# VectorE work put in pieces between the two steps on a tile's activations, with two reorderings at the ends of a four-layer mixture kernel

**Profile.** How to read it: one execution, slowest core, us unless ns; L and a number is a source line. 1 busy time by engine, 2 the same in 40 slices (tenths; PEclk the granted TensorE clock), 3 DMA queues, 4 the chain that set the end, 5 groups by cost and what they waited for, 6 DMA issues and landing times.

```text
span 968.2 us, 12285 instructions
## 1 busy us (share of the span) xinstructions
PE 960.2 (99%) x4232; PEld 788.0 (81%) x4232; DVE 671.3 (69%) x1010; ACT 532.3 (55%) x875; POOL 0.2 (0%) x4
## 2 busy tenths in 40 slices
PE   9999999999999999999999999999999999999998
PEld 8888888788777887887888888878888888788886
DVE  6887877777887657766666666765566667666655
ACT  6555555545666665555654554556545545565543
POOL 0000000000000000000000000000000000000000
PEclk9999999999999999999999999999999999999999
DMA  9622222223774431262413322534232235252201
GB/s 343 222 94 84 80 95 74 93 99 118 278 270 170 175 131 33 98 238 100 161 68 120 99 88 98 195 131 147 82 106 81 96 120 196 88 176 97 67 32 44
DMA packets 29629, 123.10 MB, mean 127 GB/s; under 512 B 4352, under 2 KB 5248, under 8 KB 29568
## 3 DMA queue, kind: packets, MB, share of 16 engines
q1 hardware_dynamic: 26256, 110.48, 32.5%
q10 hardware_dynamic: 3312, 11.85, 3.4%
HBM read 108.68 MB, written 13.63 MB: 126 GB/s over the span
## 4 chain that ended last, share of the span: by engine, by line
PE 87%; DVE 7%; ACT 3%; issue 2%; ACTq 1%; SPq 1%; DMA 1%; DVEq 0%
PE ps_first L469 7%; PE ps_first L470 7%; PE ps_first L471 7%; PE ps_second L469 6%; PE ps_second L470 6%; PE ps_second L471 6%; PE ps_out L469 6%; PE ps_out L471 6%; PE ps_out L470 6%; PE ps_mix L469 5%; PE ps_mix L471 5%; PE ps_mix L470 5%; PE ps_first L595 3%; PE ps_first L597 3%; PE ps_first L596 3%; DVE ring_lo L1149 2%
## 5 line engine op out<-in xcount | busy, mean ns | idle before, releaser
L991 ACT ACTIVATE hidden_hi<-hidden 128x512 fp32r<-128x512 f32 x160 | 101.2, 632 | 262.4 <-DVE hidden L1301 199.5
L1149 DVE TENSOR_TENSOR hidden_lo<-hidden,hidden_hi 128x512 fp32r<-128x512 f32 x224 | 154.5, 691 | 123.7 <-ACT hidden_hi L991 119.8
L1149 DVE TENSOR_TENSOR ring_lo<-raw,ring_hi 128x768 fp32r<-128x768 f32 (+1 forms) x162 | 153.3, 947 | 13.8 <-ACT ring_hi L878 9.1
L1301 DVE SCALAR_TENSOR_TENSOR hidden<-ps_second,top_w,gated 128x512 f32<-128x512 f32 x128 | 95.7, 748 | 55.2 <-PE ps_second L471 54.0
L878 ACT ACTIVATE ring_hi<-raw 128x768 fp32r<-128x768 f32 x159 | 132.2, 831 | 0.0
L980 ACT ACTIVATE gated<-ps_first 128x512 f32<-128x512 f32 x128 | 75.7, 592 | 50.8 <-PE ps_first L471 46.4
L469 PE MATMUL ps_first<-xs_hi,ring_hi 128*128 128x512 f32 x222 | 86.7, 390 | 0.1
L470 PE MATMUL ps_first<-xs_lo,ring_hi 128*128 128x512 f32 x222 | 86.4, 389 | 0.0
L471 PE MATMUL ps_first<-xs_hi,ring_lo 128*128 128x512 f32 x222 | 86.4, 389 | 0.0
L471 PE MATMUL ps_second<-xs_hi,ring_lo 128*128 128x512 f32 x222 | 86.4, 389 | 0.0
L470 PE MATMUL ps_second<-xs_lo,ring_hi 128*128 128x512 f32 x222 | 86.4, 389 | 0.0
(11 more groups left out here) (216 smaller groups left out, 1937.5 us busy)
## 6 DMA issues: line engine op xcount, KB each, us to landing
raw<-geglu_w_in SPq DMA_DIRECT2D x64, 768.0 KB, 4.3
sides<-sides_kept SPq DMA_DIRECT2D x30, 896.0 KB, 4.6
raw<-swiglu_w_in SPq DMA_DIRECT2D x15, 768.0 KB, 4.6
downs<-downs_kept SPq DMA_DIRECT2D x30, 256.0 KB, 4.6
sides_kept<-sides ACTq DMA_DIRECT2D x8, 896.0 KB, 3.6
out<-x SPq DMA_DIRECT2D x7, 512.0 KB, 4.7
x<-x_in SPq DMA_DIRECT2D x1, 2560.0 KB, 15.1
raw<-shared_w_in ACTq DMA_DIRECT2D x6, 384.0 KB, 6.4
```

What stands on the lines that cost most here:

```text
L991: act.activation(hidden_hi[:, j % 2, :], hidden[:, j % 2, :], ACT.Copy).then_inc(hid_hi_done, 1)
L1149: return dve.tensor_tensor(out_lo, whole, hi.bitcast(F32), ALU.subtract)
L1301: last = dve.scalar_tensor_tensor(out=to, in0=second, scalar=top_w[:, b, k:k + 1], in1=gate, op0=ALU.mult, op1=ALU.mult)
```

**Old kernel.**

| what | value |
|---|---|
| time before, median of 3 (lowest to highest) | 969.87 us (969.83 to 969.98) |
| the profiled execution's own time | 970.01 us |
| its span in the trace | 968.2 us |
| PE busy | 960.2 us (99%), 4232 matmuls |
| DVE busy | 671.3 us (69%) |
| ACT busy | 532.3 us (55%) |
| chain that ended last, by engine | PE 87%, DVE 7%, ACT 3%, issue 2% |
| granted TensorE clock | full in all 40 slices |

**Computes.**

```python
# x: (8, 512, 256), cond: (8, 8)
x = x + einsum('bnt,bot->bno', x, einsum('bg,got->bot', cond, W0 * mask)) + b0      # mixed linear
e = argmax(cond)                                                                     # one expert of 8, 512 wide
x = x + (silu(x @ Wu[e].T + bu[e]) * (x @ Wg[e].T + bg[e])) @ Wd[e].T + bd[e]        # SwiGLU
w, sel = two largest of softmax(cond), normalised                                    # two experts of 8, 1024 wide
x = x + sum_k w_k * (gelu(x @ G[sel_k]) * (x @ U[sel_k])) @ D[sel_k] \
      + (gelu(x @ Gs) * (x @ Us)) @ Ds                                               # and a shared expert
x = x + x @ W3.T + b3 + 2 * sum_e cond_e * (x @ A_e.T) @ B_e.T                       # low-rank mixture
```

**Patch.** VectorE's extra work in the GEGLU walk (adding a finished sample, rests of the next inputs, sums for the shared expert) is cut in halves; one half stands between `make_hidden` and `split_hidden` of a tile, the other behind it. Ahead of a pair walk that follows own tiles, the down products of the last two own tiles (four halves, before two) are taken into the first pair tile, and the rounding and the rest of the last own tile, with one weight split, move to between that pair tile's own steps on ScalarE and VectorE. A wait for all four prepared differences becomes a wait for each where it is used. In the prologue the first sample's load comes ahead of the last piece of the mixing weights and half of the mask, and the rounding of the second half of the first mixing weights moves from ScalarE to VectorE. At the end, the product of sample 6 is cut after four of its first half's six passes, and its addition stands behind the last sample's split.

```diff
@@ sync, prologue @@
+            for c in range(CT):
+                sp.dma_start(x[:, 0, c, :], x_in[0, :, c, :]).then_inc(x0_landed[c], 16)
             load_mix_w(5)
             load_mask(1)
-            for c in range(CT):
-                sp.dma_start(x[:, 0, c, :], x_in[0, :, c, :]).then_inc(x0_landed[c], 16)
@@ tensor, pair_tile @@
                     if t > 0:
                         pair_down(g - 1, *((1, 0), (1, 1), (0, 0), (0, 1))[n])
-                    elif n < 2:
-                        down_half(GEGLU, prior, TILES[GEGLU] - 1, n)
+                    else:
+                        down_half(GEGLU, prior, TILES[GEGLU] - 2 + n // CT, n % CT)
...
-                    pe.wait_ge(tx_lo_done, 4 * (pair + 1))
...
+                if t == 0:
+                    pe.wait_ge(tx_lo_done, 4 * pair + 1)
@@ tensor, own_walk and end @@
-                        mixed_half(1, LAST - 1, 0)
-                    if j < TILES[GEGLU] - 1 or not shared_follows(b):
+                        mixed_half(1, LAST - 1, 0, range(4))
+                    if j < TILES[GEGLU] - 2 or not shared_follows(b):
                         down_product(GEGLU, b, j)
...
+            mixed_half(1, LAST - 1, 0, range(4, 3 * CT))
             mixed_half(1, LAST - 1, 1)
@@ scalar, pair_tile @@
                 if t > 0:
                     split_pair_hidden(g - 1, 0)
+                else:
+                    split_hidden(GEGLU, prior, TILES[GEGLU] - 1)
 
                 act.wait_ge(p6_done, g + 1)
                 wait(act, pair_lo_done[1], g)
                 keep(hidden[:, 2, :], chain, s2_kept)
+                if t == 0:
+                    split_weights(*ahead(GEGLU, prior, prior % 2, TILES[GEGLU] - 1, 2))
@@ scalar, prologue @@
-            first_mix_w(0)
+            first_mix_w()
             copy_own(2)
-            copy_own(3)
             first_mix_x(0)
             first_mix_x(1)
+            copy_own(3)
             copy_own(4)
             act.wait_ge(first_tile_landed, 16)
             act.activation(ring_hi[:, 0, :], raw_chunk[:, 0, 0:TILE_W], ACT.Copy).then_inc(ring_hi_done, 1)
-            first_mix_w(1)
             first_input(0)
@@ vector, own_walk @@
+                    def half(k):
+                        if j == 0 and b == 0:
+                            add_out_half(SWIGLU, LAST, k)
+                        if j == 0 and b > 1:
+                            add_out_half(GEGLU, mixing, k)
+                        if j == 1 and b > 1:
+                            split_mix_x_half(1, mixing, k)
+                        if j == 2 and b == 2:
+                            add_out_half(GEGLU, 1, k)
+                        if j == 7 and b == 2:
+                            split_mix_x_half(1, 1, k)
+                        if j == INPUT_AT[b] and b != LAST:
+                            split_input_half(GEGLU, b + 1, None, k)
+                        if preparing and i % 2 == 0:
+                            combine_shared(i // 2, k)
+
                     make_hidden(GEGLU, b, j)
+                    half(0)
...
+                    if shared_follows(b) and j == TILES[GEGLU] - 1:
+                        continue
                     split_hidden(GEGLU, b, j)
+                    half(1)
@@ vector, first_mix_w @@
+                if m == 1:
+                    dve.wait_ge(own_first, 4)
+                    dve.tensor_copy(wm_hi[:, :, P:], own_w[:, :, 0, P:]).then_inc(wm_hi_done, 1)
@@ vector, end @@
-            add_mix_half(1, LAST - 1, 0)
             add_out(GEGLU, LAST)
             split_mix_x(1, LAST)
-            add_mix_half(1, LAST - 1, 1)
+            add_mix(1, LAST - 1)
             add_mix(1, LAST)
```

More of the change, by code:

```diff
@@ L61 @@
 KEPT = 2
+TX_MADE = ({3: 0, 6: 1, 9: 2}, {13: 3}, {3: 0, 4: 1, 9: 2, 10: 3})
+TX_ROUNDED = ({3: 0, 6: 1, 9: 2}, {14: 3}, {3: 0, 5: 1, 9: 2, 11: 3})
+TX_SPLIT = ({4: 0, 7: 1, 10: 2}, {15: 3}, {4: 0, 6: 1, 10: 2, 12: 3})
+INPUT_AT = (12, 14) + (8,) * (BATCH - 2)
 def own_index(layer, j):
@@ L81, in shared_follows, with tx_step @@
     return b == 1 or (b > 1 and b % 2 == 0)
+def tx_step(table, b, j):
+    if b > 2 and b % 2:
+        return None
+    return table[min(b, 2)].get(j)
 def mixed_in(b):
@@ L536, in down_product, with mixed_half @@
                     down_half(layer, b, j, m)
-            def mixed_half(layer, b, m):
+            def mixed_half(layer, b, m, passes=range(3 * CT)):
                 n = sample_no(layer, b)
@@ L542, in mixed_half @@
                 x_hi, x_lo = mix_parts(layer, b)
[L543 to L549, removed]
-                        pe.wait_ge(xm_lo_done, CT * n + c + 1)
[L552 to L555, removed]
+                if passes[0] == 0:
+                    pe.wait_ge(wm_lo_done, CT * n + m + 1)
+                    if layer == GEGLU and b == LAST:
+                        if m == 0:
+                            pe.wait_ge(gated_done, tile_no(GEGLU, LAST, TILES[GEGLU]))
+                    else:
+                        wait(pe, mix_added, CT * n + m + 1 - CT)
+                    if layer == GEGLU and b == 0:
+                        pe.wait_ge(out_added, CT * sample_no(GEGLU, 1) + m + 1)
+                for i in passes:
+                    c, part = divmod(i, 3)
+                    if m == 0 and part == 0:
+                        pe.wait_ge(xm_lo_done, CT * n + c + 1)
+                    w, x_part = ((w_hi, x_hi), (w_hi, x_lo), (w_lo, x_hi))[part]
+                    last = pe.matmul(mix_bank(layer, b, m), w[:, c, m * P:(m + 1) * P], x_part[:, c, :],
+                                     start=i == 0, stop=i == 3 * CT - 1)
+                if passes[-1] == 3 * CT - 1:
+                    last.then_inc(mix_done, 1)
             def mixed_linear(layer, b):
@@ L631, in pair_tile @@
                 pe.wait_ge(s1_kept, g + 1)
+                if t == 0:
+                    pe.wait_ge(tx_lo_done, 4 * pair + 2)
                 product(chain, PART_S2, tx_hi[:, T2, :], tx_lo[:, T2, :], False, True).then_inc(p6_done, 1)
@@ L638, in pair_tile @@
                 pe.wait_ge(s2_kept, g + 1)
+                if t == 0:
+                    pe.wait_ge(tx_lo_done, 4 * pair + 4)
                 product(chain, PART_S3, tx_hi[:, T3, :], tx_lo[:, T3, :], False, True).then_inc(p7_done, 1)
@@ L881, in split_shared, with split_combined @@
             def split_shared(t):
-                act.wait_ge(combined_step, 4 * t + 4)
+                act.wait_ge(shared_landed[t % CHUNK], 16 * (t // CHUNK + 1))
                 wait(act, sides_stored[t % 2], 16 * (t // 2))
-                wait(act, downs_stored[t % 2], 16 * (t // 2))
                 act.activation(sides[:, t % 2, 0, 0:3 * P], shared_raw[:, t % CHUNK, P:4 * P], ACT.Copy)\
                    .then_inc(shared_hi_done, 1)
+                wait(act, downs_stored[t % 2], 16 * (t // 2))
+                act.activation(downs[:, t % 2, 0, :], shared_raw[:, t % CHUNK, 4 * P:], ACT.Copy)\
+                   .then_inc(shared_hi_done, 1)
+            def split_combined(t):
+                act.wait_ge(combined_step, 4 * t + 4)
                 act.activation(sides[:, t % 2, 0, 3 * P:], combined[:, :, :].rearrange("p k w -> p (k w)"), ACT.Copy)\
-                   .then_inc(shared_hi_done, 1)
-                act.activation(downs[:, t % 2, 0, :], shared_raw[:, t % CHUNK, 4 * P:], ACT.Copy)\
                    .then_inc(shared_hi_done, 1)
@@ L1027, in own_walk @@
                 pair = b // 2
-                steps = {0: (1, 4, 7, 10), 2: (2, 3, 9, 13)}.get(b, (2, 3, 9, 10) if b % 2 == 0 else ())
                 for j in range(TILES[GEGLU]):
                     i = TILES[GEGLU] * b + j - PREPARE_FROM
+                    preparing = b < 2 and i >= 0
                     activate(GEGLU, b, None, j)
-                    if b != LAST and j == {0: 12, 1: 14}.get(b, 8):
+                    if b != LAST and j == INPUT_AT[b]:
                         split_input(GEGLU, b + 1, None)
@@ L1035, in own_walk @@
                         split_mix_x(1, 0 if b == 2 else b - 1)
+                    if b == 2 and j == 7:
+                        split_mix_x(1, 1)
+                    if shared_follows(b) and j == TILES[GEGLU] - 1:
+                        continue
                     split_hidden(GEGLU, b, j)
-                    if j - 1 in steps:
-                        split_tx(pair, steps.index(j - 1))
+                    step = tx_step(TX_ROUNDED, b, j)
+                    if step is not None:
+                        split_tx(pair, step)
                     coming = ahead(GEGLU, b, b % 2, j, 2)
@@ L1041, in own_walk @@
                         split_weights(*coming)
-                    if b < 2 and i > 0 and i % 2 == 1 and i // 2 < GEGLU_TILES:
-                        split_shared(i // 2)
-                    if b < 2 and i > 1 and i % 2 == 0 and i // 2 <= GEGLU_TILES:
+                    if preparing and i // 2 < GEGLU_TILES:
+                        if i % 2 == 0:
+                            split_shared(i // 2)
```

(132 more changed lines are left out.)

1 line of the change is left out of this document (added).

**Forecast.** The prediction took TensorE as the bound, 99% busy at full clock, with only stalls to win: 1.9 + 0.6 + 0.2 + 0.9 = 3.6 us faster, giving 966.3 us, range 964.6 to 968.2.

**Effect.** Run time went down by 1.0%.

The changed kernel takes 959.90 us (median of 4 runs, 959.61 to 960.43) against 969.85 us before (969.76 to 969.98): a ratio of 0.9898, 95% interval 0.9881 to 0.9915.

A forecast was written before the change was run, and what follows sets the result against it.

The forecast's parts named there:

- the pair entries: Entry to the pair walk: moving both ScalarE operations behind the copies, plus four down halves, gains 1.9 of about 2.6 us.
- the pieces of VectorE's work: Between a tile's two steps: halves use VectorE's idle time while ScalarE rounds; short stalls hidden by overlap may give 0.9 us.
- The prologue: At the start: TensorE waits 0.6 us for ScalarE to round the weights; with the copy on VectorE, 0.6 us gained.
- The end: Last sample: its rest's 0.3 us wait goes, but four passes instead of six cover the last tile's rest; 0.2 us gained.
- The way to slower: Half ahead of a tile's rest delays down products 0.7 us if input is late; 16 tiles at 0.4 us give 972.7; slower 0.06.

**Why the prediction was wrong in size.**

The forecast was 966.3 us, 3.6 us faster, and the kernel took 959.9 us, 9.95 us faster. The direction was right, and so was the frame: TensorE bounds the kernel, no matmul goes, only stalls can be won. The sum was too small in two of its four terms, the pair entries and the pieces of VectorE's work. In both the stalls were counted from TensorE's visible idle time, and for the pieces VectorE's mean busy share was taken as a sign that it holds nothing up.

**The main cause.** TensorE lost 9.6 us to stalls that the change removes: 4.63 us in the own tiles of samples 0, 1 and 2 and 4.61 us in the four pair walks. In the pair walks, the last two own tiles' down products fill TensorE's time while ScalarE copies partial results; with two of the four halves taken out again the kernel took 965.2 us, and each pair lost 1.3 us. In the own tiles, VectorE's extra work now stands in the 0.70 us that VectorE waits for ScalarE's rounding in each tile; with the pieces put back into their former places, but cut and spread as changed, it took 965.1 us, and the period of two tiles went from 8.16 us back to 8.57 us.

**The pair entries, taken as 1.9 us.** They gave 4.61 us. The prediction counted the five places where TensorE was seen waiting for ScalarE's copies, at the fourth product of a pair tile, and put them at 2.6 us; by the distances between matmul starts they lost 2.57 us, and all of it was won, not 1.9 us. What was not counted: four waits of 0.17 us, one in each pair, at the first tile's gate product, and 0.11 us more behind each of these nine stalls; the remainder is in shorter ones. The gate product's waits lay under the 389 ns that a matmul is shown as busy, and the list of TensorE's waits gave 1.8 us where that of the weight loads gave 3.9 + 1.7 us. The two means that the prediction named, ScalarE's work behind the copies and four halves to cover the waits, are both needed: with rounding and weight split back in front and the four halves kept, the kernel took 964.0 us, 0.98 us lost a pair, as much as pairs 1 to 3 had lost before.

**The pieces, taken as 0.9 us.** They and the new tiles for the extra work gave 4.63 us in the own tiles. "VectorE is 69% busy and rarely what TensorE waits for visibly" was the step that failed. The 69% is a mean over the kernel. While the shared expert is prepared, VectorE's list was full: 8.58 us for two tiles with nothing idle but the 0.70 us between the steps, against 8.16 us that TensorE needs. The profile's page had the hint, since its chain of waits ran for 7% through VectorE. With the pieces back in their former places, 0.69 us of sample 0's gain and 2.61 us of sample 1's were lost again, and 1.56 us of pair 0's with them. Sample 2's 1.09 us stayed won, so the place of the pieces is not its cause; that it comes from moving sample 1's addition two tiles on is likely, but not shown.

**The prologue, taken as 0.6 us.** It gave 0.14 us in the two profiles. The copy moved as forecast and its wait went, but the mixing weights now load behind the first sample, and TensorE waited 1.2 us for them. With the old order of loads and all else changed, the second SwiGLU tile started 0.2 us later still, because VectorE takes the sample's rests ahead of the copy. That start scatters between 18.46 and 19.02 us with the new prologue and between 18.75 and 19.16 us with the old one, so a gain here is not shown.

**The end, taken as 0.2 us.** It gave 0.23 us: the wait for the last sample's rest went, and a shorter one came at the last tile's down product.

**The way to slower**, that a piece delays the tile's rest by its own length, did not happen: the rest starts 1.45 us after the tile's first step before and after, since a piece of two 0.28 us sums or one 0.55 us rest fits under ScalarE's 0.63 us with its hand-over.

**The parts are not independent.** On the kernel before, the four halves and the moves at the pair entry alone gave 2.8 us (966.9 us). They win pairs 2 and 3 whole, but in pair 0 VectorE is still late out of sample 1, and TensorE waited 0.7 us for it without the down product that had covered that; at pair 1 it waited 0.5 us for the last prepared difference. With the rest of the change as well, the pair walks gave 4.61 us.

The Trainium skill, Perfetto Trace Analysis, section Identifying the Most-Contended Engine, says that the busy share of matmuls is a bad measure of how near a kernel is to its limit, because they are pipelined, and names the share of peak arithmetic and the busy share of the weight loads as the better ones. This case agrees on the first: 99% both before and after, with 9.6 us between. The weight loads' share went from 81% to 82%; it was their waits that named the places. The same page of the Trainium skill, section Optimizing Scalar/DVE Operations, says that where ScalarE or VectorE aren't full but cause bubbles elsewhere, breaking up instructions may help. Here it was where the pieces stand that helped: cut and spread, but in their old places, they left the stalls of that stretch as they were.

**What to carry to other kernels.**

Where one engine's list has a fixed wait between two steps of each tile, that wait is room: put independent work that is ready and no longer than the wait into it, and check by the start of the second step that nothing moved. To see what a nearly full TensorE loses, take the distances between matmul starts, or the waits of the weight loads, by stage; shares of the whole span and TensorE's own idle time hide stalls under 0.16 us and shorten the others by it. Where one stage hands over to another with longer dependences, keep back some work that is ready as filler, and move the other engines' work for it behind what the new stage needs first.

**What the hardware showed that was not expected.**

A stall costs more than its wait. Weight loads and matmuls of the kernel before around one stall (PEld is the weight load):

```profile
255.43 0.39 PE L471 MATMUL ps_second<-xs_hi,ring_lo 128*128 128x512 f32 x1
255.93 0.19 PEld L469 LDWEIGHTS ps_mix<-hidden_hi,ring_hi 128*128 128x128 f32 x1 [0.53 <-DVE hidden_lo L1149]
255.93 0.50 PE L469 MATMUL ps_mix<-hidden_hi,ring_hi 128*128 128x512 f32 x1
256.04 0.19 PEld L470 LDWEIGHTS ps_mix<-hidden_lo,ring_hi 128*128 128x128 f32 x1
256.27 0.39 PE L470 MATMUL ps_mix<-hidden_lo,ring_hi 128*128 128x512 f32 x1
```

The stalled matmul starts 0.50 us after the one before it, 0.27 us late, and the one behind it 0.34 us later instead of 0.23: its weight load starts 0.11 us after the stalled matmul starts, where otherwise such a load starts together with the matmul before its own. In the kernel before, a second delay of 0.08 to 0.11 us follows 22 of the 25 stalls of 0.02 us or more behind the prologue, so that a short stall can cost more in what follows it than in itself (one of 0.03 us was followed by 0.11 us).
